# One block for the start of each cross attention, and a ring of three for the experts' second weights

### What is the reference?

```python
# x (16, 64, 256); ctx (16, 1601, 256); mask (16, 1, 64, 1601)
x = x + L0_xattn(layernorm(x), ctx, ctx)            # stage A: 16 heads of 16, softmax(q k^T) v, Wo
x = x + L0_attn(layernorm(x))                       # stage B: RWKV
x = x + L0_ffn(layernorm(x))                        # stage C: one of 8 experts per token
x = x + L1_xattn(layernorm(x), ctx, ctx, mask)      # stage D: as A, with biases and a mask
x = x + L1_attn(layernorm(x))                       # stage E
x = x + L1_ffn(layernorm(x))                        # stage F

# L0_ffn: every token goes to its best expert e
expert_idx = argmax(softmax(x @ Wr)); p_max = max(softmax(x @ Wr))
out = p_max * (gelu(x @ W1[e] + b1[e]) @ W2[e] + b2[e])     # W1[e] 256x1024, W2[e] 1024x256
```

### Which lines change?

The blocks of normalisation, queries and attention become one. A list FIRST sets the order in which TensorE transposes the normalised tokens ("n"), projects queries ("q"), keys ("k") and values ("v") of the first sequence; ScalarE keeps the results in the same order, each in one of three banks. The four score rounds stand behind the units of ROUND_BEHIND. The high parts of the weights and of the first sequence's context are made by ScalarE, the low parts by GpSimd; the context has four raw buffers where it had two. The statistics run in two halves. The first mask of stage D is loaded at the start and scaled by VectorE. In the experts' stage the eight loads of the second weights, and TensorE's reads of expert numbers, go; each slot loads its second weights into a ring of three behind its first weights. The router's weights and the first biases are laid out in DRAM as they lie on chip.

```diff
-def query_stage(nc, chip, cross, yT, wq, bq, scale, qT, tag):
...
-        self.raw = [sb(f"raw{i}", [P, HALVES, BANK]) for i in range(2)]
+        self.raw = [sb(f"raw{i}", [P, HALVES, BANK]) for i in range(4)]
...
+    def high(self, act, j):
+        w, cols = self.width(j), slice(BANK * j, BANK * j + self.width(j))
+        act.wait_ge(self.raw_in[j], 16)
+        self.nc.scalar.activation(self.xh[:, :, cols], self.raw[j][:, :, 0:w], ACT.Copy).then_inc(self.ctx_hi_done, 1)
+    def low(self, pool, m, j):
+        w, cols = self.width(j), slice(BANK * j, BANK * j + self.width(j))
+        pool.wait_ge(self.ctx_hi_done, 4 * m + j + 1)
+        self.nc.gpsimd.tensor_tensor(self.xl[:, :, cols], self.raw[j][:, :, 0:w],
+                                     self.xh[:, :, cols].bitcast(F32), ALU.subtract).then_inc(self.ctx_ready, 1)
...
-FIRST_UNITS = 15
+FIRST = [("n", 0, 0), ("n", 0, 1), ("q", 0, 0), ("k", 0, 0), ("k", 0, 1), ("v", 0, 0), ("k", 0, 2), ("v", 0, 1),
+         ("v", 0, 2), ("k", 0, 3), ("v", 0, 3), ("v", 0, 4), ("v", 0, 5), ("v", 0, 6), ("q", 1, 0), ("k", 0, 4),
+         ("k", 0, 5), ("k", 0, 6), ("k", 0, 7), ("n", 1, 0), ("n", 1, 1), ("q", 0, 1), ("q", 1, 1)]
+ROUND_BEHIND = {("k", 0, 1): 0, ("k", 0, 2): 1, ("k", 0, 3): 2, ("v", 0, 4): 3}
+EXP_FROM = 14
...
+            weight("wk")
+            cross.load(sp, 0, 0)
+            weight("wq")
+            weight("wv")
+            for j in range(1, 4):
+                cross.load(sp, 0, j)
             if masked:
+                for t, n in zip(biases, ("bq", "bk", "bv")):
+                    sp.dma_start(t[:, :], loads[n]).then_inc(bias_in, 16)
                 masks(0)
...
+            weight_low(0, "wk", wk)
+            cross.low(pool, 0, 0)
+            weight_low(1, "wv", wv)
+            cross.low(pool, 0, 1)
+            wait_kept(pool, ("q", 0, 0))
+            spread(0, slice(0, 1))
+            cross.low(pool, 0, 2)
+            cross.low(pool, 0, 3)
+            wait_kept(pool, ("q", 1, 0))
+            spread(0, slice(1, 2))
             context(1)
...
+            for unit in FIRST:
+                kind, i, k = unit
+                if kind == "n":
+                    turn_y(i, k)
+                elif kind == "q":
+                    q_unit(i, k)
...
+                if unit in ROUND_BEHIND:
+                    scores(0, ROUND_BEHIND[unit])
+            pe.wait_ge(set_up, 2 if masked else 3)
+            pe.wait_ge(project_free, len(FIRST))
...
+            root(0)
+            weight_high("wk", wk)
+            cross.high(act, 0)
+            root(1)
+            weight_high("wv", wv)
+            for i, unit in enumerate(FIRST):
+                kind, a, b = unit
+                if i == 2:
+                    cross.high(act, 1)
+                    act.wait_ge(bias_ready, BIASES)
+                if i == 3:
+                    cross.high(act, 2)
+                    cross.high(act, 3)
+                if EXP_FROM <= i < EXP_FROM + 8:
+                    exp(0, (i - EXP_FROM) // 4, (i - EXP_FROM) % 4)
+                if kind == "n":
+                    keep_turned(a, b)
...
+            sums(0)
+            variance(0)
+            sums(1)
+            normed(0)
+            variance(1)
+            normed(1)
+            if masked:
+                dve.wait_ge(mask_in[0], 32)
+                nc.vector.tensor_scalar(mf[0][:, :], mf[0][:, :], -1.0e9, None, ALU.mult).then_inc(mask_ready, 1)
...
-        def load_w2(sp):
-            for e in range(E):
-                sp.dma_start(w2[:, FC * e:FC * e + FC, :],
-                             w2_d[e:e + 1, :, :].rearrange("a (f p) n -> p (a f) n", p=P)).then_inc(w2_in, 16)
...
+        w2 = [sb(f"w2_{i}", [P, FC, D]) for i in range(RING)]
...
                              ).then_inc(w1_in[s % RING], 16)
+                after(sp, down_done, s - RING + 1)
+                sp.dma_start(w2[s % RING][:, :, :], w2_d[bass.ds(e, 1), :, :].rearrange("a (f p) n -> p (a f) n", p=P)
+                             ).then_inc(w2_in[s % RING], 16)
...
-            def down(s, e):
+            def down(s):
+                pe.wait_ge(w2_in[s % RING], 16 * (s // RING) + 16)
                 pe.wait_ge(gelu_done, FC * s + FC)
...
-            pe.wait_ge(slots_ready, 1)
-            expert = [pe.value_load(which_int[0:1, s:s + 1], min_val=0, max_val=E - 1) for s in range(SLOTS)]
...
-            pe.wait_ge(w2_in, 16 * E)
```

More of the change, by code:

```diff
@@ L262, in __init__ @@
         self.nc, self.ctxT = nc, ctxT
-        self.raw = [sb(f"raw{i}", [P, HALVES, BANK]) for i in range(2)]
+        self.raw = [sb(f"raw{i}", [P, HALVES, BANK]) for i in range(4)]
         self.xh, self.xl = sb("ctx_hi", [P, HALVES, KPAD], F32R), sb("ctx_lo", [P, HALVES, KPAD], F32R)
-        self.raw_in = [chip.sem(f"raw_in{i}{tag}") for i in range(2)]
+        self.raw_in = [chip.sem(f"raw_in{i}{tag}") for i in range(4)]
         self.ctx_hi_done, self.ctx_ready = chip.sem("ctx_hi_done" + tag), chip.sem("ctx_ready" + tag)
@@ L295 @@
 LATE = 7
-FIRST_UNITS = 15
+FIRST = [("n", 0, 0), ("n", 0, 1), ("q", 0, 0), ("k", 0, 0), ("k", 0, 1), ("v", 0, 0), ("k", 0, 2), ("v", 0, 1),
[3 more added lines that the diff above has]
+EXP_FROM = 14
 def unit_order():
-    order = [("k", 0, k) for k in range(4)] + [("v", 0, u) for u in range(7)] + [("k", 0, k) for k in range(4, 8)]
+    order = list(FIRST)
     for m in range(1, NB):
@@ L325, with cross_by_rows @@
 UNIT, ROUND = unit_order(), round_order()
-def cross_by_rows(nc, chip, cross, qT, attnT, wk, wv, bk, bv, mask, late, late_in, tag):
+def cross_by_rows(nc, chip, cross, qT, attnT, loads, raw_w, wk, wv, biases, scale, mask, late, late_in, tag):
     masked = mask is not None
@@ L347, in cross_by_rows @@
         parts, low = sb("max_parts", [P, 4, 4]), sb("neg_max", [P, 2, 4])
+        spare = maps[1][:, :, :].rearrange("p j k -> p (j k)")
+        y = spare[:, 0:NT * D].rearrange("p (n c) -> p n c", c=D)
+        yT = spare[:, NT * D:NT * D + HALVES * TOK].rearrange("p (h c) -> p h c", c=TOK)
+        stats, mv = sb("stats", [P, NT, 6]), sb("mv", [P, NT, 2])
+        var, std, rstd = [sb(n, [P, NT]) for n in ("var", "std", "rstd")]
+        bq, bk, bv = biases
         kept, rec, own0 = sb("out_copy", [P, P]), sb("rec", [P, P]), sb("own0", [P, T])
@@ L362, in cross_by_rows @@
         turned, moved_act, moved_dve, values_done = sem("turned"), sem("moved_act"), sem("moved_dve"), sem("values_done")
+        norm_chain, var_ready, std_ready, y_ready, y_turned, q_projected = [
+            sem(n) for n in ("norm_chain", "var_ready", "std_ready", "y_ready", "y_turned", "q_projected")]
+        w_in, w_hi_done, w_lo_done = {n: sem(n + "_in") for n in ("wk", "wv", "wq")}, sem("w_hi_done"), sem("w_lo_done")
+        bias_in, bias_ready, pads = sem("bias_in"), sem("bias_ready"), sem("pads")
+        BIASES = 1 if masked else 3
         out_kept, out_step, scored_sums = sem("out_kept"), sem("out_step"), sem("scored_sums")
@@ L405, in masks, with weight @@
                                  mask[m:m + 1, :, :].rearrange("a q k -> (a q) k")).then_inc(mask_in[m % 2], 16)
+            def weight(n):
+                sp.dma_start(raw_w[n][:, :, :], loads[n]).then_inc(w_in[n], 16)
+            weight("wk")
[4 more added lines that the diff above has]
+                cross.load(sp, 0, j)
             if masked:
+                for t, n in zip(biases, ("bq", "bk", "bv")):
+                    sp.dma_start(t[:, :], loads[n]).then_inc(bias_in, 16)
                 masks(0)
@@ L426, in context, with spread @@
                     cross.split(pool, m, j)
+            def spread(m, part):
+                n = part.stop - part.start
+                nc.gpsimd.tensor_tensor(
+                    qs[m % 2][:, part, :].rearrange("p h (a t) -> p h a t", t=T),
+                    qT[:, part, T * m:T * m + T].rearrange("p h (a t) -> p h a t", a=1).to_broadcast([P, n, 2, T]),
+                    chip.cst("head_of_pair").rearrange("p (h a t) -> p h a t", h=1, t=1)
+                    .to_broadcast([P, n, 2, T]), ALU.mult).then_inc(q_ready, 1)
             def spread_queries(m):
@@ L440, in masks @@
                 nc.gpsimd.tensor_scalar(mf[m % 2][:, :], mf[m % 2][:, :], -1.0e9, None, ALU.mult).then_inc(mask_ready, 1)
-            spread_queries(0)
+            nc.gpsimd.memset(xh[:, :, KEYS:KPAD].bitcast(F32), 0.0).then_inc(pads, 1)
+            nc.gpsimd.memset(xl[:, :, KEYS:KPAD].bitcast(F32), 0.0).then_inc(pads, 1)
             if masked:
-                masks(0)
+                pool.wait_ge(bias_in, 48)
+                nc.gpsimd.tensor_scalar(bq[:, :], bq[:, :], scale, None, ALU.mult).then_inc(bias_ready, 1)
+            else:
+                for b in biases:
+                    nc.gpsimd.memset(b[:, :], 0.0).then_inc(bias_ready, 1)
+            weight_low(0, "wk", wk)
[8 more added lines that the diff above has]
+            spread(0, slice(1, 2))
             context(1)
@@ L455, in wait_bank @@
             def wait_bank(unit):
```

(105 more changed lines are left out.)

68 lines of the change are left out of this document (18 added, 50 removed).

### What does the profiler show before the change?

The page is one execution under the profiler, slowest core; times in us unless marked ns, Lnnn a source line. Parts: engine busy times, 40 slices in busy tenths (PEclk is TensorE's granted clock), DMA queues, the critical chain, the costliest instruction groups (busy, mean ns, idle before and its releaser), DMA issues. The chain is left out here.

```text
span 2356.4 us, 60046 instructions
## 1 busy us (share of the span) xinstructions
PE 2071.3 (88%) x25136; PEld 1579.9 (67%) x25136; DVE 1347.8 (57%) x3549; ACT 1091.2 (46%) x2087; POOL 474.8 (20%) x377
## 2 busy tenths in 40 slices
PE   6899999999999985567996899999999999997874
PEld 3677777777777762346994677777777777764453
DVE  4466666666666657834114466666666666663685
ACT  1644545554454543511321455554555554451681
POOL 2311112221111100211002333332223333200010
PEclk9999999999999997787998999999999999996857
DMA  2111111111111001032321311121211112100000
GB/s 87 40 47 30 30 30 30 39 33 45 30 30 30 17 2 54 1 107 99 115 100 47 83 44 53 45 61 44 58 44 44 53 46 61 30 2 21 1 1 25
DMA packets 62413, 103.60 MB, mean 44 GB/s; under 512 B 15417, under 2 KB 30914, under 8 KB 62146
## 3 DMA queue, kind: packets, MB, share of 16 engines
q1 hardware_dynamic: 62146, 99.76, 14.4%
HBM read 98.70 MB, written 1.05 MB: 42 GB/s over the span
## 5 line engine op out<-in xcount | busy, mean ns | idle before, releaser
L628 DVE CUSTOM_DVE_ANT_0 maps_d<-scores_d,mask_scaled_d 128x512 f32<-128x512 f32 (+1 forms) x512 | 263.6, 572 | 212.3 <-PE scores_d L491 205.1
L628 DVE CUSTOM_DVE_ANT_0 maps_a<-scores_a,no_mask_a 128x512 f32<-128x512 f32 (+1 forms) x512 | 263.6, 572 | 208.7 <-PE scores_a L491 208.7
L501 PE MATMUL turn_a<-const,maps_a 128*128 128x128 f32 (+1 forms) x1664 | 259.3, 282 | 21.3 <-DVE mapsT_a L656 15.4
L501 PE MATMUL turn_d<-const,maps_d 128*128 128x128 f32 (+1 forms) x1664 | 259.3, 282 | 21.3 <-DVE mapsT_d L656 15.3
L501 PEld LDWEIGHTS turn_d<-const,maps_d 128*128 128x128 f32 (+1 forms) x1664 | 184.3, 142 | 79.2 <-issue 30.2
L501 PEld LDWEIGHTS turn_a<-const,maps_a 128*128 128x128 f32 (+1 forms) x1664 | 184.2, 142 | 79.2 <-issue 30.2
L580 ACT ACTIVATE mapsT_a<-turn_a 128x512 f32<-128x512 f32 x224 | 129.7, 595 | 230.6 <-PE turn_a L501 230.5
L580 ACT ACTIVATE mapsT_d<-turn_d 128x512 f32<-128x512 f32 x224 | 129.7, 595 | 230.4 <-PE turn_d L501 230.3
L585 ACT ACTIVATE maps_a<-maps_a,neg_max_a 128x1024 f32<-128x1024 f32 (+1 forms) x256 | 222.0, 952 | 1.9 <-DVE neg_max_a L635 1.9
L585 ACT ACTIVATE maps_d<-maps_d,neg_max_d 128x1024 f32<-128x1024 f32 (+1 forms) x256 | 222.0, 952 | 1.9 <-DVE neg_max_d L635 1.9
L284 POOL CAST ctx_hi_a<-raw_a 128x1024 fp32r<-128x1024 f32 x64 | 55.0, 860 | 585.0 <-PE project_a L110 451.1
(11 more groups left out here) (395 smaller groups left out, 4409.0 us busy)
## 6 DMA issues: line engine op xcount, KB each, us to landing
raw_a<-in_ctxT SPq DMA_DIRECT2D x48, 512.0 KB, 3.9
raw_d<-in_ctxT SPq DMA_DIRECT2D x48, 512.0 KB, 3.9
w_c<-in_L_ffn_W SPq DMA_DIRECT2D x23, 1024.0 KB, 5.3
mask_scaled_d<-in_mask SPq DMA_DIRECT2D x32, 400.2 KB, 5.2
raw_a<-in_ctxT SPq DMA_DIRECT2D x16, 65.0 KB, 2.0
raw_d<-in_ctxT SPq DMA_DIRECT2D x16, 65.0 KB, 2.0
x<-in_x SPq DMA_DIRECT2D x1, 1024.0 KB, 5.8
Wk_c_b<-in_L_attn_Wk_c SPq DMA_DIRECT2D x1, 1024.0 KB, 7.0
```

Of the source, the lines that this page charges most:

```text
L501: ins = nc.tensor.transpose(TP[at % 2][0:r, P * j:P * j + P], maps[g % 2][:, j, P * t:P * t + r], chip.ident)
L628: nc.vector.tensor_tensor_reduce(maps[b][:, j, cols], SC[j][:, 0:w], mf[m % 2][:, cols] if masked else none[:, 0:w], 1.0, NEG, ALU.add, AL ...
```

### What were the times without the change?

| | |
|---|---|
| median of three runs | 2361.56 us |
| profiled execution: its own time, and its span | 2358.21 us, 2356.4 us |
| TensorE matmul (PE) busy | 2071.3 us, 88% |
| VectorE (DVE), ScalarE (ACT), GpSimd (POOL) busy | 57%, 46%, 20% |
| first statistics of stage A | 8.40 us |
| stage C: first statistics, and those of stage D | 1040.33, 1264.71 us |
| load of one expert's weights, issue to landing (23 of them, 1024 KB each) | 5.3 us |
| slot of the experts: up products of two slots in a row begin | 1180.44, 1189.38 us |

### What happened to the run time?

Faster: a run takes 1.5% less time than it did.

The kernel after the change takes 2325.53 us (median; 2325.08 to 2326.63), against 2360.78 us for the kernel before in the same comparison: a ratio of 0.9853 (95% interval 0.9836 to 0.9870), about 35 us less. The forecast was 2318 us, with a range of 2307 to 2332. The profiled execution took 2325.12 us, its span 2323.3 us, 33.1 us less than before.

| stretch | before, us | after, us | difference |
|---|---|---|---|
| up to the first statistics | 8.4 | 8.0 | -0.4 |
| A, cross attention | 883.0 | 873.9 | -9.1 |
| B, not touched | 149.0 | 150.1 | +1.1 |
| C, experts | 224.4 | 206.4 | -18.0 |
| D, masked cross attention | 901.5 | 894.1 | -7.4 |

What follows compares the result with a forecast made beforehand. TensorE was taken to set the time nearly everywhere, so only its waits before three stages could shrink: 8.5 + 7.9 + 12 + 15 = 43 us off 2361.6 us gives 2318 us, range 2307 to 2332.

Steps and rivals of the forecast that it cites:

- The two waits priced for the experts: Experts' stage: TensorE's waits before the block and before the dispatch go, gaining 8.5 us and 7.9 us.
- the 27 us forecast for the cross attentions: Starts of both cross attentions: 12 us gained in the first and 15 us in the masked one.
- The experts' block began late because SyncE was issuing loads: Experts, first wait: without the eight second-weight loads the block begins about 0.9 us behind ScalarE, 8.5 us gained.
- TensorE's fifteen reads of expert numbers stood in front of the dispatch: Experts, second wait: 11.47 us in which TensorE only reads expert numbers; the static ring removes the reads, 7.9 us gained.
- The ring of second weights would not stall the slots: Experts' slots: 2 MB a slot, 1 MB landing in 5.3 us, a slot lasting 8.94 us; no stall expected.
- The feared case, a slot of 14.2 us: Experts' slots: queued second weights serialise each slot, 79 us over fifteen slots, time 2397 us; slower had chance 0.03.
- The first cross attention would gain 12 us: From first statistics to first turn of maps: 7.4, 2 and 6 us gained, about 3 us back, 12 us net.
- 7.4 from the query products: Cross attention start: only a quarter of the query products (2.5 us of 9.9) stands before the first scores, 7.4 us gained.
- 2 from two block ends: Cross attention start: two block ends, 2 us gained.
- 6 from casts off GpSimd: Cross attention start: casts taken off GpSimd and the earlier rounds, 6 us gained.
- late transposes, query products and copies: Before the first turn of maps: late transposes, query products and ScalarE copies it waits for give back about 3 us.
- The masked cross attention would gain 3 us more, 15 us: Masked cross attention: also stops waiting for its mask, loaded and scaled at the block's start, so 15 us, not 12.

### Why was the prediction right?

The change made the kernel 35 us faster (2360.8 to 2325.5 us, ratio 0.985) because TensorE stands still for less time in front of three stages: 18.0 us less in the experts' stage, 9.1 us in the first cross attention and 7.4 us in the masked one. The forecast was 2318 us, 43 us less, and the measured time lies inside its range of 2307 to 2332 us. The two waits priced for the experts were right within 0.6 us (16.4 us forecast, 16.9 measured); of the 27 us forecast for the cross attentions 16.5 came, and the total still fell inside because the range was wide enough for that.

**The experts' block began late because SyncE was issuing loads: right.** The kernel before issued all eight loads of second weights, 1 MB each, during the normalisation; the prediction priced this at 8.5 us. After the change the router's products begin 11.5 us behind the first statistics instead of 20.6, 9.1 us earlier. With only the eight loads of second weights moved behind the normalisation, and everything else as before, they also begin at 11.5 us, and the kernel takes 2350.0 instead of 2359.9 us. The experts' first biases, in pieces of 32 bytes and with a layout that changed too, had no part in it. The block begins 0.3 us behind ScalarE's last copy, where the forecast had 0.9. In the trace of the kernel before, SyncE's own waits in this stretch show none for a load to land: it issued to the end.

```profile
SPq L1259 <- DVE which_int_c L1465: 16.3, 1, 16.3
SPq L84 <- PEq L84: 0.6, 1, 0.6
SPq L131 <- PEq L131: 0.2, 1, 0.2
```

These are all the waits of SyncE's queue between 1040 and 1100 us of the kernel before (who waited for whom, us in total, times, longest).

**TensorE's fifteen reads of expert numbers stood in front of the dispatch: right.** Priced at 7.9 us, measured 7.8: the dispatch begins 2.4 us behind the first permutation's start instead of 10.2. With only the reads put back, it begins 10.2 us behind it again, and the kernel takes 2333.0 us, 7.5 us more.

**The ring of second weights would not stall the slots: right.** From dispatch to the next stage it takes 177.3 us before and 177.4 after, though 30 loads of 1 MB run where 15 ran and a load lands in 6.8 us in the median instead of 5.3. The feared case, a slot of 14.2 us, did not come; with the experts' change alone the kernel takes 2341.9 us, 18.0 us less than the kernel before. In the trace of that run the stage takes 207.4 us, 17.0 less than before, which is the two waits (9.1 and 7.8 us). In the trace of the whole change it takes 206.4 us, 1.0 less again: the mean granted clock over the 32 router products was 0.79 instead of 0.50, so they took 4.6 us to the logits instead of 7.0, while a subtraction on VectorE took 1.4 us instead of 0.2 and ended 0.1 us behind GpSimd's split. With the experts' change alone the clock there was 0.50, as before; why it was higher after the whole change, no run shows.

**The first cross attention would gain 12 us: the step that failed is what comes back.** The forecast took 15.4 us off the way to the maxima of the first scores (7.4 from the query products, 2 from two block ends, 6 from casts off GpSimd) and gave back 3 us between them and the first turn of maps, TensorE's first transposes of exponential maps, with which the attention loop begins; the 3 us were for late transposes, query products and copies. Measured, the maxima are complete 18.0 us earlier, but the first turn of maps follows them by 19.3 us instead of 9.9, so 9.4 us came back and 8.6 were left. How the 18.0 us divide among the three shares, no run took apart. Work moved behind the maxima is not saved: from first statistics to first turn TensorE is busy 38.9 us before and 37.6 after, but 14.8 us of it now stand behind the maxima instead of 4.2; what the change saves is mostly TensorE's idle time, 20.3 us before and 13.0 after. The other part of the reason is the order of the list of units. ScalarE works strictly by it: exponential, copy, exponential, copy. The second half's tokens are transposed at its end, their copies stand behind exponentials, the query products wait for the copies, and the turn, whose banks the units use, waits for the copies of those products.

Moving these units ahead of the last keys but leaving them between the exponentials changed nothing (2325.6 us; TensorE stood 4.0 us there instead). Moving the transposes and their copies ahead of the first exponential, with the three query products behind, gave 2315.7 us: the gap shrank to 14.6 us in both cross attentions. So 4.7 to 5.5 of the 9.4 to 10.2 us that came back were this wait. The other 4.6 us can be read in the trace of that run: the turn begins 0.1 us behind ScalarE's last copy, and ScalarE works without a pause from its first exponential to that copy, 10.8 us (42.71 to 53.55) where it was 7.0 us before the change (60.59 to 67.54). Now all eight exponentials, three copies of queries, one of values and four of keys stand there; before, six exponentials and three copies of keys did. The other 0.7 us pass ahead of the first exponential.

**TensorE's clock made that wait dearer.** The granted clock of the kernel after, in the stretches around it (columns: stretch, its length, then us and count of busy time of TensorE's products, its weight loads, VectorE, ScalarE and GpSimd, the granted clock, and the share and GB/s of the transfers):

```profile
42.00:46.00 4.00, 4.00 (x18) 3.06 (x17) 1.10 (x1) 3.99 (x6) 1.51 (x3) 1.00 0.00 0
46.00:50.00 4.00, 2.71 (x18) 1.99 (x16) 0.00 (x0) 4.00 (x7) 3.92 (x3) 1.00 0.18 25
50.00:54.00 4.00, 1.56 (x3) 0.69 (x4) 0.00 (x0) 3.01 (x6) 3.92 (x3) 0.85 0.65 202
54.00:58.00 4.00, 3.81 (x7) 1.34 (x5) 0.00 (x0) 0.84 (x2) 1.79 (x4) 0.72 0.61 182
```

Up to 47 us TensorE is full and its clock is at 1.00 (2.4 GHz). Then it has only eight transposes to do until 52.4 us, and the mean of the clock is 0.85 and 0.72 in the next two stretches: TensorE ran at half (1.2 GHz) in part of them. The products of one query unit (x4 in the rows) take 3.42 us there, and 1.88 us at 40.71, where the clock was whole; these 1.5 us lie on the way to the first turn. The Trainium skill, page "TensorE: Matmul & The Clock Gate", part 1, says that the clock has these two levels and follows how busy TensorE has been; this trace agrees, with 3.42 against 1.88 us.

**The masked cross attention would gain 3 us more, 15 us: wrong, it gained 7.4.** The larger part is the same step: its maxima are complete 17.5 us earlier, where the forecast's shares add up to 18.4, but from them to the first turn it takes 20.1 us instead of 9.9, so 10.2 us come back where 3 were priced. Its wait for the mask did go, but another took its place. GpSimd's first real operation scales the query bias, and the biases are now issued behind the whole first context. In the kernel before they were issued ahead of it, and GpSimd waited 5.1 us; now it waits 10.2 us, and the low parts and the first maxima (22.2 us behind the statistics, 18.5 in the unmasked one) wait with it. With this wait moved behind two low parts the first maxima come at 19.2 us, the first turn 52.0 us behind the statistics instead of 55.5, and the kernel takes 2320.2 us. The size differs between executions: in four traces with the wait in place it lasted 10.0 to 13.9 us and the first maxima came at 20.8 to 26.2 us, so by the first maxima it costs 1.6 to 7.0 us.

**What stays open.** Stages that the change does not touch were 1.7 us longer in the trace after; stage B took 148.9 to 150.1 us over all traces, so this is read as scatter between executions and was not looked into. The masked stage took 894.1 us in the trace after and 891.0 us in the run with the reads of expert numbers put back, which leaves that stage as it is; so its gain in these traces is 7.4 to 10.5 us. Why the biases arrive sooner in one execution than in another was not looked into either.

### What carries over to other kernels?

Before fusing blocks to start earlier, follow the chain to the first instruction of the loop behind them, on each engine in its own order: here the maxima came 18 us earlier, and half of it went back in a list that put work behind the maxima and copies, on which products wait, behind exponentials. A small load at the end of a queue (1 KB of bias) that an engine waits for first holds back all that engine's later work; wait for it where it is used. And eight large loads that nothing needs yet can still hold a block, by the time that it takes to issue them.

### What did the hardware show that was not expected?

Issuing a 1 MB load could take SyncE far longer than the first ones suggest. In the kernel before, the eight loads of second weights (in rows of 1 KB) took it 0.57 to 3.05 us each:

```profile
L1192 SPq DMA_DIRECT2D w_c<-in_L_ffn_W x8: 573/2590/3047, 1042.1 to 1057.8; - x8
DMA to landing us min/median/max: 7.1/10.8/11.9
```

(nanoseconds of one issue: least, median, most). After the change the same 1 MB, issued once per slot, takes 0.37 us in the median; among the ring's first loads, issued close behind one another, one took 4.50 us. A read of an expert number into a register cost TensorE, as an estimate, about 0.69 us, worked out from (1087.45 - 1077.10) / 15: from the numbers' being ready to the first product of the dispatch in the kernel before. And the last bias load of 1 KB, issued at 1243.23 behind the first context's loads, released GpSimd only at 1248.70, 5.5 us later; in the run with the transposes' copies ahead of the exponentials it was 8.8 us (1237.21 to 1246.05).
